# VectorE's loop of the graph stage begins at slot 0 of a fetch block

### Which function is being tuned?

```python
def graph_layer(x, L, adjacency, ...):
    L_norm = 2.0 * L / (eigvalsh(L)[-1] + 1e-8) - eye(N)
    h = relu(layernorm(einsum('mn,bnf->bmf', L_norm, x) @ Wc + bc, g1, be1))
    x1 = h + x
    attn = softmax(where(adjacency > 0, q @ k.T / sqrt(hd), -1e9))   # 4 heads of 64
    x2 = layernorm(x1 + (attn @ v) @ Wo + bo, g2, be2)
    return layernorm(x2 + gelu(x2 @ W1 + b1) @ W2 + b2, g3, be3)

x = x + graph_layer(layernorm(x), adj, adj, ...)
# 8 experts, the best 2 of each token, weights renormalised
x = x + moe(layernorm(x), router_w, w1, b1, w2, b2)
```

### What does the change do?

```diff
-def pipeline(eng, count, depth, tick, first, start=0, step=2):
+def pipeline(eng, count, depth, tick, first, start=0, step=2, slot=None):
 
     assert (start + first) % step == 0 and first >= depth - 1
     assert (count - first) % step == 0
     for u in range(start, start + first):
         tick(Group(eng, u))
-    with eng.Fori(start + first, start + count - 1, step) as i:
+    with eng.bass.Fori(start + first, start + count - 1, step, engines=[eng.engine],
+                       head_slot=None if slot is None else {eng.engine: slot}) as i:
         cache = {}
         for u in range(step):
             tick(Group(eng, u, i, cache))
...
             dve.wait_ge(w_loaded[1], 16 * 10)
-            pipeline(dve, NG, 8, tick, 10)
+            pipeline(dve, NG, 8, tick, 10, slot=0)
```

### What does the profiler show before the change?

The page is one execution under the profiler, slowest core; times in us unless marked ns, Lnnn a source line. Parts: engine busy times, 40 slices in busy tenths (PEclk is TensorE's granted clock), DMA queues, the critical chain, the costliest instruction groups (busy, mean ns, idle before and its releaser), DMA issues.

```text
span 2001.8 us, 46297 instructions
## 1 busy us (share of the span) xinstructions
PE 1842.3 (92%) x13636; PEld 1446.3 (72%) x13637; DVE 1673.5 (84%) x5393; ACT 1266.7 (63%) x3147; POOL 784.6 (39%) x665
## 2 busy tenths in 40 slices
PE   5689999999999999999999999999839999899996
PEld 3467777777777777877777777777627778777775
DVE  4677999989898988989889898987748888788886
ACT  1456666656576656666566666656528889766664
POOL 0011123333223333323333322433636666666665
PEclk9899999999999999999999999999959999999999
DMA  4001111221111211111121111121345555477774
GB/s 125 13 28 38 30 38 51 69 79 50 48 50 51 78 63 53 50 48 53 54 84 56 48 50 48 50 62 54 104 134 166 177 170 163 133 231 227 232 233 126
DMA packets 149851, 181.07 MB, mean 90 GB/s; under 512 B 21339, under 2 KB 132957, under 8 KB 149600
## 3 DMA queue, kind: packets, MB, share of 16 engines
q1 hardware_dynamic: 123616, 112.19, 20.8%
q0 software_dynamic: 26112, 67.55, 9.1%
HBM read 99.49 MB, written 84.38 MB: 92 GB/s over the span
## 4 chain that ended last, share of the span: by engine, by line
PE 79%; DVE 10%; issue 6%; ACT 2%; POOL 1%; DMA 1%; DVEq 0%; SPq 0%; ACTq 0%; POOLq 0%
PE D L1317 16%; PE D L1327 14%; PE D L1533 10%; PE D L1515 9%; PE D L1342 6%; PE D L1370 4%; PE D L1295 4%; PE D L1355 3%; PE D L1501 3%; PE D L1378 3%; PE D L1361 2%; PE D L1308 2%; DVE st L793 2%; PE D L1302 2%; DVE yb L805 1%
## 5 line engine op out<-in xcount | busy, mean ns | idle before, releaser
L540 POOL TENSOR_TENSOR prob<-prob,rinv 128x1024 f32<-128x1024 f32 x64 | 124.9, 1951 | 771.5 <-DVE rinv L1111 530.9
L546 POOL DMA_INDIRECT choice_rows<-row_out,slot_now x256 | 254.5, 994 | 152.9 <-DVE row_out L1165 89.1
L602 ACT ACTIVATE prob<-prob,nmx 128x128 f32<-128x128 f32 x512 | 197.7, 391 | 71.3 <-DVE nmx L944 71.3
L1533 PE MATMUL D<-m_w,prob 128*128 x1728 | 222.4, 276 | 16.8 <-issue 13.1
L1317 PE MATMUL D<-w_f,hid 128*128 128x256 f32 x1024 | 232.0, 386 | 0.0
L1317 PEld LDWEIGHTS D<-w_f,hid 128*128 128x128 f32 x1024 | 200.2, 195 | 32.1 <-issue 1.9
L1533 PEld LDWEIGHTS D<-m_w,prob 128*128 128x128 f16 x1728 | 157.1, 97 | 76.9 <-issue 48.9
L580 POOL DMA_INDIRECT partial_sums<-x,idx x144 | 165.7, 1151 | 98.4 <-DVE x L1250 60.5
L580 POOL DMA_INDIRECT out_dram<-x,idx x144 | 160.9, 1117 | 88.1 <-DVE x L1250 47.3
L745 ACT ACTIVATE prob<-D,m_b 128x256 f16<-128x256 f32 x288 | 120.8, 471 | 90.4 <-PE D L1515 89.5
L1327 PE MATMUL D<-x2s,w_f 128*128 128x512 f16 x768 | 177.4, 382 | 0.0
(11 more groups left out here) (269 smaller groups left out, 4459.1 us busy)
## 6 DMA issues: line engine op xcount, KB each, us to landing
x_in<-in_x_dram SPq DMA_DIRECT2D x32, 512.0 KB, 5.5
x_res<-in_x_dram SPq DMA_DIRECT2D x32, 512.0 KB, 4.8
row_out<-choice_rows SPq DMA_DIRECT2D x36, 260.0 KB, 2.8
row_out<-choice_rows SPq DMA_DIRECT2D x36, 258.0 KB, 2.9
x<-choice_rows SPq DMA_DIRECT2D x18, 260.0 KB, 2.8
x<-choice_rows SPq DMA_DIRECT2D x18, 258.0 KB, 3.1
hb<-partial_sums SPq DMA_DIRECT2D x18, 256.0 KB
yb<-partial_sums SPq DMA_DIRECT2D x18, 256.0 KB
```

The costliest lines, as they stand in the source:

```text
L540: return pool.tensor_tensor(prob[:, jj], prob[:, jj], rinv[:, jj].unsqueeze(2).to_broadcast([P, 8, P]), ALU.mult)
L546: pool.indirect_dma_start(out=slots[k], in_=row_out[:, g.par(), j, FROM[k]:FROM[k] + WIDTH[k]], in_offset=None, out_offset=bass.IndirectOf ...
L602: last = act.activation(prob[:, jj, i], prob[:, jj, i], ACT.Exp, bias=nmx[:, jj, i:i + 1], scale=float(1 / np.sqrt(HD)), accum_out=rsum[:, ...
L1533: last = pe.matmul(D2[:, b.par() * 512 + j * D:b.par() * 512 + (j + 1) * D], hS[:, b.par(), p, c, j * P:(j + 1) * P], m_w[:, 1, a, ds(e * ...
```

### How fast was the old version?

| | before |
|---|---|
| median of 3 runs | 2008.92 us (2004.42 to 2009.81) |
| the profiled execution, its own time | 2003.51 us |
| its span in the trace | 2001.8 us |
| TensorE matmul busy | 1842.3 us (92%) |
| VectorE busy | 1673.5 us (84%) |
| ScalarE busy | 1266.7 us (63%) |
| mean granted TensorE clock | 0.97 |
| chain that ended last, by engine | PE 79%, DVE 10%, issue 6%, ACT 2% |

### Faster or slower?

New time over old: 0.9754, so faster.

The changed kernel took 1957.06 us (median of four runs, 1953.93 to 1962.23), the kernel before 2006.92 us in the same comparison: ratio 0.9754, 95% interval [0.9727, 0.9781]. The profiled execution's span went from 2001.8 to 1952.2 us, 49.6 us less.

A forecast was written before the change was run, and what follows sets the result against it. The prediction took TensorE to set the pace in the graph stage's loop. Removing its 30.5 us of waits, with one fetch at the loop's entry included, gave 2009 less about 29 us, 1980 us, range 1970 to 2007.

The forecast's parts named there:

- the idle time between two like instructions was code on its way: VectorE at each jump back in the graph stage: 5.56 us between first and second bn_stats is waiting for the next instruction block.
- the rival, that the whole stall moves to the head: VectorE's loop head: the same mechanism leaves 5.85 us per jump there, 2009 us in total; chance 13%.
- the jump's target would still have to be fetched: VectorE's loop head: fetching seems to take about 2.8 us per jump, mostly under queued work; a longer fetch leaves some idle time.
- the one fetch that was charged at the loop's entry: Entry of VectorE's loop: one instruction fetch, included in the saving of about 29 us.
- the first 2.8 us of VectorE's lateness are free: Graph loop: of 5.85 us idle per jump only about 3.05 reached TensorE, so 2.8 us costs nothing.
- The sum: Whole kernel: 2009 less about 29 us gives 1980 us, one fetch at the loop's entry included.
- The term of the loop: Graph stage's loop: about 29 us saved, from TensorE's ten waits before the scores, 30.5 us together.
- The slower rival: Experts' loops: shifted across a boundary, 16 or so jumps cost 60 us against 30 gained, about 2039 us; slower chance 0.10.

### Why the time fell by more than was predicted

The main cause: in the kernel before, the end of an instruction block lay between the first and the second bn_stats of VectorE's loop, so VectorE stood idle there for code at each of ten jumps back, 4.9 to 5.9 us a time (58.6 us in all with the idle time at the loop's head). Behind its late statistics ScalarE's copy of pT came late, and behind that the attention scores of TensorE, which sets the pace and lost 45.7 us in the loop by it: 30.5 us of waits and 15.2 us because matmuls behind most of these waits ran at the lower clock. From slot 0 neither is left, and the kernel went from 2006.92 to 1957.06 us. With the changed kernel's loop moved, and 14 small copies of 1.1 us a pass added, so that the block's end fell at the bn_stats again, it took 2007.28 us, where the kernel before took 2000.75 us beside it. VectorE's lateness is enough for most of the loss: 5.65 us of plain extra work in each pass of the changed kernel, with no code to wait for, took it to 1996.85 us.

Point by point, with 1980 us predicted and 1970 to 2007 us as the range:

- That the idle time between two like instructions was code on its way, and that a head away from the block's end removes it: right. The queue of instruction loads went from 85 to 35 packets, VectorE's 58.6 us of idle time to none. With that the rival, that the whole stall moves to the head and the time stays at 2009 us, did not come about either.
- That the jump's target would still have to be fetched in each pass, and the next block too, with perhaps some idle time left at the head: wrong. By the packets nothing is loaded in a pass any more: the loop's code stays loaded when it begins at a block's first slot. Begun at slot 128 it does too (36 packets, 1957.89 us); begun at slot 200 it is loaded in every pass (87 packets), at 0.5 us of idle time a jump and 1958.7 us. So the end of the loads explains nothing of the time by itself: loads that are covered by work cost next to nothing. Nor does the one fetch that was charged at the loop's entry (30.5 less 29, 1.5 us) show: no idle time stands ahead of the first pass, whose bn_stats begin at 358.81 us.
- That the first 2.8 us of VectorE's lateness are free and only the rest reaches TensorE, as a wait before its attention scores: right. With 2.7 us of extra work of VectorE in each pass the changed kernel took 1957.74 us and TensorE did not wait before these scores; with 5.65 us TensorE waited 2.56 us a pass.
- The sum, "2009 less about 29 us": this is the step that failed. It priced TensorE's wait at its own length and left out what follows it. A wait of about 3 us was followed in seven of ten passes by scores at the lower clock, up to 2.08 us (granted clock 0.50) in place of 1.16 us (1.00). In all the loop's matmuls took 833.36 us of busy time before and 818.20 us after. The term of the loop measured 45.7 us, not 29. In the kernel before with TensorE's waits filled by 28.8 us of repeated matmuls, VectorE's stall left alone, the time fell from 2001.25 to 1989.5 us, ratio 0.9944 [0.9928, 0.996], and ten passes without the repeats took 818.8 us of busy time: the clock's term, shown with the stall still there.
- The slower rival, that padding shifts the experts' loops across a boundary: it did not happen. That stage took 512.80 us before and 510.70 us after.

About 4 us of the span's 49.6, shared by the drain and the experts' stage, were not traced to a cause. The kernel with the loop at slot 128 takes the same 818.26 us for ten passes as the changed one, yet its span was 1957.3 us against 1952.2: 5.1 us outside these passes. So the 4 us may be the scatter from one execution to the next.

### What carries over to other kernels?

Idle time without a releaser in the midst of like instructions, once per pass of a loop and always at the same instruction, was here code that had not come. Look then at where the loop lies in its blocks, and see that no block ends within some 6 us of work behind the head; that is an estimate from the 5.99 and 5.75 us between the head's first work and the instruction that had to wait, in the kernel before and in the one with the block's end put back. Begun at slot 0 or 128 this loop loaded nothing in a pass. Price a wait of the pacing engine by the busy time of what runs behind it too: the waits' 30.5 us stood in the list of waits, the 15.2 us of lower clock only in the busy time and the granted clock. A wait that can't be removed may be worth filling with repeated work: here that gave 0.6% back without touching the stall.

### What had not been expected of the hardware

The lower clock is not certain after a wait of a given length: in the changed kernel with VectorE late by the same 5.65 us in each pass, TensorE waited 2.56 us each time, and the scores then took 1.16 us after the wait that ended at 966.85 us and 2.08 us after the one that ended at 540.03 us. Waits of up to 1.11 us, in the kernel with the filled wait, left the clock of the loop at 1.00.

A loop can load its code anew in every pass and lose almost nothing: begun at slot 200 (87 packets) the kernel took 1958.7 us, begun at slot 128 (36 packets) 1957.89 us.
